# Expert stage of a graph and mixture layer: four banks for the down sums, a count of finished tiles for each group of row tiles, and a wait for each half of the second weights

### What is the reference?

```python
idx = jnp.argmax(probs, axis=-1)
pos = (jnp.cumsum(one_hot, axis=0) * one_hot).sum(-1).astype(jnp.int32) - 1
kept = pos < C
buf = jnp.zeros((E, C, D), dtype=h.dtype).at[idx, pos_safe].set(x, mode='drop')
hmid = jax.nn.relu(jnp.einsum('ecd,edf->ecf', buf, w1) + b1[:, None, :])   # D = 256, F = 1024
ybuf = jnp.einsum('ecf,efd->ecd', hmid, w2) + b2[:, None, :]
y_tok = ybuf[idx, pos_g] * (prb * kept)[:, None]
y = jnp.nan_to_num(y, nan=0.0, posinf=10000.0, neginf=-10000.0)
```

### What was edited?

The down sums go through banks 4, 5, 2 and 3 in turn. Since banks 2 and 3 also take hidden slices, slices 2 and 3 of the first group wait for VectorE's reads of the expert before, and the third down tile waits until ScalarE has taken all hidden slices. The counter `down_ready` becomes one for each group of row tiles. The wait for both halves of the low second weights ahead of `down` becomes a wait for one half ahead of each half of the first tile's sum. VectorE makes the low rows of a pair one tile later, behind the repair. A skipped group whose counter starts at zero is no longer waited for. The semaphore `pads_set` is merged into `consts`, whose thresholds rise by 3.

```diff
+YB = (4, 5, 2, 3)
...
-    down_ready, y_read, y_scaled, y_dve, y_fixed, y_ready = (
-        sem(n) for n in ("down_ready", "y_read", "y_scaled", "y_dve", "y_fixed", "y_ready"))
+    down_ready = [sem(f"down_ready{g}") for g in range(len(GROUPS))]
+    y_read, y_scaled, y_dve, y_fixed, y_ready = (
+        sem(n) for n in ("y_read", "y_scaled", "y_dve", "y_fixed", "y_ready"))
...
             for signal, before, n in signals:
-                eng.wait_ge(signal, before)
+                if not fixed(before, 0):
+                    eng.wait_ge(signal, before)
                 eng.sem_inc(signal, n)
...
             if more:
-                act.wait_ge(down_ready, (e + 1) * CT)
+                for g, (_, n) in enumerate(GROUPS):
+                    act.wait_ge(down_ready[g], (e + 1) * n)
                 high_w2(e + 1)
...
                     pe.wait_ge(hid_full_set, e * UPS + g * FC + f + 1)
+                    if g == 0 and f in YB[2:] and not fixed(e, 0):
+                        pe.wait_ge(y_read, e * CT + 2 - len(YB) + YB.index(f) + 1)
...
-                    pe.wait_ge(y_read, e * CT + c + 1)
-                    y_ps = bank[4 + c % 2][0:w, 0:D]
+                    if not fixed(e, 0) or c >= len(YB):
+                        pe.wait_ge(y_read, e * CT + c + 3 - len(YB))
+                    if c == 2:
+                        pe.wait_ge(hid_full_set, (e + 1) * UPS + 4)
+                    y_ps = bank[YB[c % len(YB)]][0:w, 0:D]
                     for f in range(FC):
                         if g + c == 0:
                             pe.wait_ge(hid_lo_set, e * UPS + f + 1 + NH)
+                        if g + c == 0 and f % (FC // 2) == 0:
+                            pe.wait_ge(w2_lo_set, e * 2 + 1 + f // (FC // 2))
...
-                    ins.then_inc(down_ready, 1)
+                    ins.then_inc(down_ready[g], 1)
...
-            pe.wait_ge(w2_lo_set, e * 2 + 2)
             for g, (t0, n) in enumerate(GROUPS):
-                if_filled(pe, count, g, lambda: down(g), ((down_ready, e * CT + t0, n),))
+                if_filled(pe, count, g, lambda: down(g), ((down_ready[g], e * n, n),))
...
-                        dve.wait_ge(down_ready, t + 1)
-                        v_.tensor_tensor(y_sum[c % 2][0:w, :], bank[4 + c % 2][0:w, 0:D], b2_all[k][0:w, :], ALU.add
+                        dve.wait_ge(down_ready[g], e * n + c - t0 + 1)
+                        v_.tensor_tensor(y_sum[c % 2][0:w, :], bank[YB[c % len(YB)]][0:w, 0:D], b2_all[k][0:w, :], ALU.add
                                          ).then_inc(y_read, 1)
                     if c > t0:
                         fix(c - 1)
-                    if g == 0 and more:
-                        low_rows(e + 1, rows_behind(c))
+                    if g == 0 and c and more:
+                        low_rows(e + 1, rows_behind(c - 1))
```

More of the change, by code:

```diff
@@ L439, in build @@
     cum_ps = bank[4][:, 384:384 + ROUTE_W * NE].rearrange("p (b e) -> p b e", e=NE)
-    pads_set, src_in, head_in, pad_src = sem("pads_set"), sem("src_in"), sem("head_in"), sem("pad_src")
+    src_in, head_in, pad_src = sem("src_in"), sem("head_in"), sem("pad_src")
     consts, x_in, w_in, pool_c = sem("consts"), [sem(f"x_in{g}") for g in range(4)], sem("w_in"), sem("pool_c")
@@ L724, in _ @@
                      allow_slow_non_contiguous=True).then_inc(head_in, 16)
-        sp.wait_ge(pads_set, 3)
+        sp.wait_ge(consts, 3)
         body = src[0:(P - 1) * EP].rearrange("(p j) -> p j", j=EP)
@@ L837, in _ @@
         g = nc.gpsimd
-        g.memset(src_raw[:, TAIL:NT], NPAD - 1).then_inc(pads_set, 1)
-        g.memset(xn_all[:, NB - 1, :], 0.0).then_inc(pads_set, 1)
-        g.memset(head_raw[:, SC:SC + 1], NPAD - 1).then_inc(pads_set, 1)
+        g.memset(src_raw[:, TAIL:NT], NPAD - 1).then_inc(consts, 1)
+        g.memset(xn_all[:, NB - 1, :], 0.0).then_inc(consts, 1)
+        g.memset(head_raw[:, SC:SC + 1], NPAD - 1).then_inc(consts, 1)
         g.iota(iota_v[:, :], pattern=[[1, P]], base=0, channel_multiplier=0,
@@ L878, in _ @@
         mark(next_col[:, :], ALU.not_equal, P - 1, 1.0, [[-1, P]], 1).then_inc(consts, 1)
-        pool.wait_ge(consts, 11)
+        pool.wait_ge(consts, 14)
         mark(fold, ALU.not_equal, -LOW, 1.0, [[-1, LOW]], 1).then_inc(consts, 1)
@@ L1337, in early_steps @@
         def early_steps():
-            act.wait_ge(consts, 6)
+            act.wait_ge(consts, 9)
             for n in range(4):
@@ L1621, in column_norms @@
             pe.wait_ge(wkv_prep, WKV["sq_set"])
-            pe.wait_ge(consts, 20)
+            pe.wait_ge(consts, 23)
             for h in range(2):
@@ L1631, in early_steps @@
         def early_steps():
-            pe.wait_ge(consts, 3)
+            pe.wait_ge(consts, 6)
             t_.matmul(hist_ps, zeros16[:, 0:2 * LOW], zeros16[:, 0:HIGH], start=True, stop=False)
-            pe.wait_ge(consts, 6)
+            pe.wait_ge(consts, 9)
             pe.wait_ge(pool_c, 11)
@@ L1654, in early_steps @@
                 if s == 3:
-                    pe.wait_ge(consts, 21)
+                    pe.wait_ge(consts, 24)
                     tiles_less(0, 0)
@@ L2133, in _ @@
         dve.wait_ge(head_in, 16)
-        dve.wait_ge(pads_set, 3)
+        dve.wait_ge(consts, 3)
         link(v_.tensor_scalar(head_i[:, :], head_raw[:, :], P - 1, None, ALU.bitwise_and))
@@ L2138, in _ @@
         link(v_.tensor_copy(head_h16[:, :, :], head_i[:, :].unsqueeze(2).to_broadcast([SP_, 16, 2])))
-        dve.wait_ge(consts, 3)
+        dve.wait_ge(consts, 6)
         def marks(out, iota, keys, op):
@@ L2314, in keys_begin @@
             dve.wait_ge(base_set, 4)
-            dve.wait_ge(consts, 20)
+            dve.wait_ge(consts, 23)
             dve.wait_ge(degin_set, 3)
```

### Where does the old version spend its time?

One profiled execution on the slowest core, in us unless ns is written; L12 is line 12 of the kernel. 1 busy time (PEld: TensorE's weight loads), 2 busy tenths in 40 slices (PEclk: granted clock), 3 DMA queues, 4 the chain that ended last, 5 costly groups with the idle time before them and its releaser, 6 DMA issues. The chain is left out here.

```text
span 1337.7 us, 37028 instructions
## 1 busy us (share of the span) xinstructions
PE 1240.8 (93%) x13488; PEld 1041.2 (78%) x13489; DVE 1118.0 (84%) x2065; ACT 860.3 (64%) x2018; POOL 921.6 (69%) x706
## 2 busy tenths in 40 slices
PE   4799999985989999999999999999988999899996
PEld 3466666653878999998899998999874979888986
DVE  7899999989989888788888988788964777768786
ACT  4588888776546666656666666666654666584654
POOL 7447774324178887887888888888835587767574
PEclk8799999996999999999999999999999999999999
DMA  9211111003945554556444556544634343432220
GB/s 302 70 41 61 50 46 34 30 25 136 257 109 109 104 105 107 104 100 140 92 92 94 122 103 130 106 96 88 126 87 148 125 148 101 131 124 84 89 71 27
DMA packets 99519, 137.49 MB, mean 103 GB/s; under 512 B 16102, under 2 KB 76030, under 8 KB 99345
## 3 DMA queue, kind: packets, MB, share of 16 engines
q0 software_dynamic: 49040, 68.09, 25.9%
q1 hardware_dynamic: 50320, 67.33, 15.2%
HBM read 96.93 MB, written 47.45 MB: 108 GB/s over the span
## 5 line engine op out<-in xcount | busy, mean ns | idle before, releaser
L1820 PE MATMUL bank<-reg_b,reg_a 128*128 128x256 f16 x4116 | 550.6, 272 | 2.0 <-ACT reg_a L1387 1.9
L1078 POOL DMA_INDIRECT reg_a<-h_rows,reg_w x229 | 424.5, 1854 | 69.8 <-issue 69.8
L1387 ACT ACTIVATE reg_a<-bank 128x392 f16<-128x392 f32 x672 | 321.8, 497 | 213.9 <-PE bank L1812 203.7
L2145 DVE TENSOR_TENSOR reg_c<-iota_v,reg_c 128x2048 f16<-128x2048 f16 (+1 forms) x270 | 353.3, 1325 | 62.7 <-PE bank L1812 57.1
L1820 PEld LDWEIGHTS bank<-reg_b,reg_a 128*128 128x128 f16 x4116 | 367.4, 97 | 38.7 <-issue 2.7
L1812 PE MATMUL bank<-reg_a,reg_c 128*128 128x98 f16 x2688 | 224.8, 208 | 12.7 <-DVEq L2796 4.5
L1812 PEld LDWEIGHTS bank<-reg_a,reg_c 128*128 128x128 f16 x2688 | 184.9, 99 | 28.5 <-issue 14.7
L2145 DVE TENSOR_TENSOR reg_a<-iota_h,reg_c 128x1568 f16<-128x1568 f16 x168 | 162.7, 969 | 0.0
L2101 PE MATMUL bank<-w_hi,hid_hi 128*128 128x256 f32 (+1 forms) x368 | 107.4, 292 | 11.7 <-DVE w_lo L2893 6.3
L2103 PE MATMUL bank<-w_hi,hid_lo 128*128 128x256 f32 (+1 forms) x368 | 104.8, 285 | 0.0
L2102 PE MATMUL bank<-w_lo,hid_hi 128*128 128x256 f32 (+1 forms) x368 | 104.7, 285 | 0.0
(11 more groups left out here) (408 smaller groups left out, 2406.2 us busy)
## 6 DMA issues: line engine op xcount, KB each, us to landing
reg_b<-in_L_ffn_w SPq DMA_DIRECT2D x16, 1024.0 KB, 7.1
h_rows<-reg_b POOLq DMA_DIRECT2D x14, 896.0 KB, 9.2
tok_rows<-reg_e SPq DMA_DIRECT2D x24, 512.0 KB
x_t<-in_x SPq DMA_DIRECT2D x24, 256.0 KB
xnT_t<-xnT_rows SPq DMA_DIRECT2D x24, 256.0 KB
out<-reg_e SPq DMA_DIRECT2D x24, 256.0 KB
reg_a<-h_rows,reg_w POOLq DMA_INDIRECT x245
xnT_rows<-xnT_t SPq DMA_DIRECT2D x13, 256.0 KB, 2.0
```

The costliest lines, as they stand in the source:

```text
L1078: ins = g.indirect_dma_start(out=acc[i % 2][r][k], out_offset=None, in_=h_rows, in_offset=at, compute_op=ALU.add)
L1387: return a.activation(AT[k].rearrange("p h (w t) -> p h w t", w=2)[:, :, :, s * GROUP:(s + 1) * GROUP], tile_ps[bk][:, 0:GROUP * 2 * NB].r ...
L1820: ins = t_.matmul(agg_ps[k][:, 0:D], AT[k][:, h, :], h_all[:, half, h, :], start=(first and h + half == 0), stop=(last and h == NB - 1 and ...
L2145: return v_.tensor_tensor(out.rearrange("p t (v u) -> p t v u", u=2), iota.rearrange("p (v u) -> p v u", u=2).unsqueeze(1).to_broadcast(sh ...
```

### What were the times without the change?

| | |
|---|---|
| time, median of 3 runs | 1339.37 us (1338.39 to 1339.86) |
| the profiled execution's own time | 1338.9 us |
| its span | 1337.7 us |
| TensorE busy | 1240.8 us, 93% of the span |
| VectorE busy | 1118.0 us, 84% |
| ScalarE busy | 860.3 us, 64% |
| GpSimd busy | 921.6 us, 69% |
| mean granted TensorE clock | 0.977 |

### Faster or slower?

New time over old: 1.007, so slower.

The changed kernel takes 1349.2 us (median of 6 runs, 1346.11 to 1350.13); the kernel before took 1338.87 us beside it (median of 6). It is slower by 10.3 us: the ratio is 1.007, with a 95% interval of 1.006 to 1.0081. The profiled execution took 1350.13 us, its span is 1348.9 us, and the mean granted clock is 0.976.

What follows compares the result with a forecast made beforehand. TensorE was taken to bound the expert stage, with VectorE's chain counting too after full experts. Terms: -1.5 + 3.5 + 4 + 1.8 = +7.8 us, about 5 taken, giving 1344.0 us, range 1335 to 1351.

Steps and rivals of the forecast that it cites:

- the two mechanisms: At changes of expert: low rows made after a repair, and the third hidden slice waiting for the count of skipped tiles.
- added costs: At changes of expert and in full experts: 3.5 us at one change, 4 at three others, 1.8 for lost idle time.
- Late low rows: Low rows follow a repair: fourth transposes over 2 us late at one change; 0.6 us lost in each of three full experts.
- The count of skipped tiles: Next expert's third hidden slice waits until after VectorE's last repair: after 1100.3, where TensorE began it at 1097.52.
- The discount: On the whole sum: of +7.8 us about 5 taken, since moved repairs may meet fewer long operations.
- the half waits: Down sums starting after half of the second weights: 0.5 us gained for all of the 6.3 us weight wait.
- the dropped wait for own sums: Dropping the wait for the own sums may take 1 us off the 6.0 us of issue gaps.
- the banks: Full experts' 4.2 us of bank waits: little gain expected, as TensorE should wait for VectorE in the next expert.

### Why was the prediction right in direction and too small in size?

The forecast was 1344.0 us, slower, with a range of 1335 to 1351; measured were 1349.2 us against 1338.9. The direction and the two mechanisms were right; several terms were mis-sized. The forecast's added costs came to 9.3 us and its gains to 1.5. With both costly parts put back the kernel is 3.9 us faster than before, and the two parts together add 14.2 us to that. So both sides were too small, and the errors partly cancelled in the sum.

**Main cause.** The change makes TensorE wait longer for VectorE's repairs of the output tiles (the operations that replace nan and infinite values). It does so in two ways. The low rows, the low part of the next expert's transposed rows, now stand behind a repair, and the transposes that need their bank wait for them (11.4 us in seven places). And banks 2 and 3 are released to the next expert's hidden slices by a count that VectorE completes, where groups are skipped, only at the end of an expert's last repair (6.9 us in four places). With both put back the kernel takes 1335.0 us; with the late rows alone 1345.3 us, with the four banks alone 1347.6 us, with both 1349.2 us. The costs do not add up. With both, the waits for low rows are 11.4 us and not 14.2, those for the count 6.9 us and not 12.6, and the stretches of low clock sum to 5.1 us and not to 6.8 and 10.3.

**Late low rows: right mechanism, too small.** The forecast counted over 2 us at one change of expert, where a repair with a 3.30 us operation came ahead of the rows. In each full expert it counted 0.6 us, the idle time that VectorE loses. Measured were waits at the transposes in seven places. At that change of expert the wait was 1.06 us, at the third group of transposes and not the fourth, as the long operation now met the repair of an earlier tile. In each of the three full experts the third group waited 2.0 us, 6.0 us in all and not 1.8. The step that failed was to count no wait of the transposes in the full experts. The long operation has its like in every expert but the last (1.5 to 2.6 us in the changed kernel, 0.28 us undisturbed): GpSimd makes the low first weights in 4.6 us, and each repair that meets it ends just behind it (1136.10 against 1135.95 us in one full expert). With GpSimd's operation cut to about 0.5 us, no transpose waited for low rows, and the late rows cost 3.7 us and not 10.3.

The Trainium skill, "SBUF — State Buffer", section "Who interferes with whom", says that VectorE and GpSimd share one pair of ports, that a VectorE operation with two SBUF inputs or in a two-port mode takes part in this, and that whoever comes first holds it for the whole instruction. The traces agree with the last point: a predicated copy, 0.45 us as a rule, that began 0.36 us after GpSimd's operation took 4.58 us and ended 0.3 us after it. That the ports are the reason was not tested by itself.

**The count of skipped tiles: right mechanism, too small.** The forecast said that the third hidden slice would wait until after the last repair. At the change of expert that it worked out, the slice starts 0.4 us after it; at the other two changes behind two skipped groups 0.5 and 0.7 us after it, and behind one skipped group as the repair's last operation ends. (In the kernel before, the last repair there ends at 1100.92 us; the 1100.3 us of the forecast is the end of the operation ahead of its last.) With the tiles counted ahead of the last repairs, four banks and early rows take 1338.0 us instead of 1347.6, and the waits fall from 12.6 us to none: the bank was free, the count was late. For both costs together the forecast had 3.5 us at the change that it worked out and 4 us at the three other changes behind skipped groups. Measured were waits of 2.1 us and of 10.1 us.

**The discount: wrong.** The terms summed to +7.8 us, and about 5 were taken, since moved repairs might meet fewer long operations. They met no fewer: each of GpSimd's seven long operations held up a repair in the changed kernel, and six of the seven in the kernel before. The undiscounted sum was nearer to the measured +10.3 us.

**The clock: left out.** After its longest wait, 2.93 us, TensorE was granted about half of its clock for a stretch; hidden matmuls took 0.63 us, not 0.39. Against the kernel before, stretches of low clock add only 1.7 us. Against the kernel with both parts put back, which shows none, they add 5.1 us.

**The gains: too small for the counts and halves, right for the banks.** The forecast gave 1.5 us to the half waits and the dropped wait for own sums. The kernel that keeps only these, with the merged counter, is 3.9 us faster than before. In it the issue gaps at the changes of expert, 6.0 us before, are no longer listed, and neither are the 6.3 us of waits for the second weights. As the forecast said of the halves, first down sums now wait for the last low hidden tiles instead, 3.0 us. Which of the parts gives how much was not tried. For the banks the forecast expected no gain, as TensorE would wait for VectorE in the next expert instead. No gain came: with the skipped tiles counted early, four banks take 298.5 us for the expert stage and two take 298.3 us. The reason holds in part, as 1.9 us of the 4.2 us of bank waits came back as waits for VectorE's low hidden tiles, and stretches of low clock add 3.4 us.

### What carries over to other kernels?

A counter that releases a buffer should be counted up where the buffer comes free, for skipped work too; counted in a branch behind other work, it turns a bank that nobody uses into a wait. Before work is moved behind another piece in an engine's program, look up the longest, not the usual, time of that piece, what else runs then, and who waits for what was moved. Where two engines run closely behind each other, parts of a change have to be timed one by one and together: here two losing parts hid a third that won 0.3%, and their costs alone (10.3 and 12.6 us) say little of their cost together (14.2 us).

### What did the runs show of the hardware?

The size of the GpSimd effect was not expected: one operation of 4.6 us for each expert after the first, seven in all, cut to about 0.5 us, took 10.6 us off the kernel with two banks and early low rows. The listed waits of TensorE for VectorE in that kernel, from 1020 us on, are 8.2 us in all.

Waiting can cost twice: after an idle stretch of TensorE of 3.76 us, the granted clock was 0.50, and the next matmuls were slow as well. It does not always: in the kernel before, the clock fell after waits of 2.86 and 1.99 us, but not after one of 2.64 us. Two windows of the kernel with four banks and early low rows (columns: us, busy time of PE, PEld, DVE, ACT and POOL, granted clock, DMA share, GB/s; PEld is TensorE's weight load):

```profile
1098.00:1101.00 3.00, 0.05 (x1) 0.00 (x0) 2.71 (x7) 2.94 (x5) 2.74 (x3) 1.00 0.44 131
1101.80:1105.00 3.20, 3.19 (x8) 2.52 (x9) 2.00 (x3) 0.06 (x1) 2.71 (x4) 0.50 0.29 109
```
